# The first feed-forward layer, from a stage of its own into the recurrence stage

## What was changed

`phase_l1` no longer runs. Its 256 units are emitted inside `phase_p2`, one after each pair of heads (32 tiles x 8 pairs), with the PSUM tile `ps4` for both products of a unit. The weights of a panel, the output tile and the Silu tile have one buffer each. The panel of the next tile is loaded after the last unit of a tile.

```diff
+    def l1_load_panel(oc):
+        sm = "DG" if oc % 2 == 0 else "DH"
+        kb.emit("gpsimd", lambda e, oc=oc: e.dma_start(
+            out=l1_wbb[:, 0:1024], in_=io["w1t"][oc]),
+            waits=[("T", l1_state["mm_after"])], inc=sm)
+        v = kb.emit("gpsimd", lambda e, oc=oc: e.dma_start(
+            out=l1_wbb[:, 1024:2048], in_=io["w2t"][oc]), inc=sm)
+        l1_ldq.append((sm, v))
...
+    def l1_emit_unit():
+        u = l1_u[0]
...
+        oc, tt = u // 8, u % 8
+        t0 = tt * 512
+        w1 = ([l1_ldq[oc]] if tt == 0 else []) + W(fr["psG"])
+        for dc in range(8):
+            kb.emit("tensor", lambda e, dc=dc, t0=t0, first=(dc == 0): e.matmul(
+                ps4[:, 0:512], l1_wbb[:, dc * 128: dc * 128 + 128],
+                xn[:, dc * T + t0: dc * T + t0 + 512], start=first, stop=(dc == 7)),
+                waits=(w1 if dc == 0 else []), inc=("T" if dc == 7 else None))
+        t1 = kb.cnt["T"]
+        for dc in range(8):
+            kb.emit("tensor", lambda e, dc=dc, t0=t0, first=(dc == 0): e.matmul(
+                ps4[:, 512:1024], l1_wbb[:, 1024 + dc * 128: 1024 + dc * 128 + 128],
+                xn[:, dc * T + t0: dc * T + t0 + 512], start=first, stop=(dc == 7)),
+                waits=(W(fr["psH"]) if dc == 0 else []), inc=("T" if dc == 7 else None))
+        t2 = kb.cnt["T"]
+        kb.emit("scalar", lambda e, oc=oc: e.activation(
+            l1_tsl[:], ps4[:, 0:512], AF.Silu, scale=l1_s1[:, oc:oc + 1]),
+            waits=[("T", t1), ("V", l1_state["ts"])]
...
+        kb.emit("vector", lambda e, oc=oc: e.scalar_tensor_tensor(
+            l1_hsb[:], ps4[:, 512:1024], l1_s2[:, oc:oc + 1],
+            l1_tsl[:], op0=ALU.mult, op1=ALU.mult),
+            waits=[("T", t2), ("A", a1), ("DS", l1_state["st"])]
...
+        kb.emit("scalar", lambda e, oc=oc, t0=t0: e.dma_start(
+            out=io["h_dram"][oc, :, t0:t0 + 512], in_=l1_hsb[:]),
+            waits=[("V", v1)], inc="DS")
...
+        if tt == 7:
+            l1_state["mm_after"] = kb.cnt["T"]
+            if oc + 1 < 32:
+                l1_load_panel(oc + 1)
...
                 for l, h in lanes:
                     frl[l]["bX"] = [("A", frl[l]["axw"])]
+                if P2_HEADS is None and P2_TSEC >= 5:
+                    l1_emit_unit()
...
-def build_program(phases=("p0", "l1", "p2", "l2", "l3", "fin"), expose=(), p2_nseg=NSEG):
+def build_program(phases=("p0", "p2", "l2", "l3", "fin"), expose=(), p2_nseg=NSEG):
```

More of the change, by code:

```diff
@@ L439, in phase_p2 @@
     ps4 = kb.ps("p2_ps4", (128, 1024), stack=pstk)
+    l1_s1 = L("p2l1_s1", [128, 32], F32)
+    l1_s2 = L("p2l1_s2", [128, 32], F32)
+    l1_wbb = L("p2l1_wbb", [128, 2 * 1024], BF16)
+    l1_hsb = L("p2l1_h", [128, 512], BF16)
+    l1_tsl = L("p2l1_t", [128, 512], BF16)
     for dc in range(8):
@@ L477, in W @@
         return out
+    kb.emit("scalar", lambda e: e.dma_start(out=l1_s1[:], in_=io["s1"][:]), inc="DS")
+    kb.emit("scalar", lambda e: e.dma_start(out=l1_s2[:], in_=io["s2"][:]), inc="DS")
+    l1_sc_ds = kb.cnt["DS"]
+    l1_ldq = []
+    l1_state = {"mm_after": 0, "st": 0, "ts": 0}
+    def l1_load_panel(oc):
[6 more added lines that the diff above has]
+        l1_ldq.append((sm, v))
@@ new lines, in phase_p2 @@
+    l1_load_panel(0)
+    l1_u = [0]
+    def l1_emit_unit():
+        u = l1_u[0]
+        if u >= 256:
+            return
+        l1_u[0] = u + 1
+        oc, tt = u // 8, u % 8
[16 more added lines that the diff above has]
+            waits=[("T", t1), ("V", l1_state["ts"])]
+            + ([("DS", l1_sc_ds)] if u == 0 else []), inc="A")
+        a1 = kb.cnt["A"]
+        fr["psG"] = [("A", a1)]
+        kb.emit("vector", lambda e, oc=oc: e.scalar_tensor_tensor(
+            l1_hsb[:], ps4[:, 512:1024], l1_s2[:, oc:oc + 1],
+            l1_tsl[:], op0=ALU.mult, op1=ALU.mult),
+            waits=[("T", t2), ("A", a1), ("DS", l1_state["st"])]
+            + ([("DS", l1_sc_ds)] if u == 0 else []), inc="V")
+        v1 = kb.cnt["V"]
+        fr["psH"] = [("V", v1)]
+        l1_state["ts"] = v1
+        kb.emit("scalar", lambda e, oc=oc, t0=t0: e.dma_start(
+            out=io["h_dram"][oc, :, t0:t0 + 512], in_=l1_hsb[:]),
+            waits=[("V", v1)], inc="DS")
+        l1_state["st"] = kb.cnt["DS"]
+        if tt == 7:
+            l1_state["mm_after"] = kb.cnt["T"]
+            if oc + 1 < 32:
+                l1_load_panel(oc + 1)
@@ L892, in phase_p2 @@
         fr["osg"] = [("DS", kb.cnt["DS"])]
+    while l1_u[0] < 256:
+        l1_emit_unit()
     env["p2_done"] = True
```

## The computation

```python
# x: (8, 4096, 1024)
xn = layernorm(x)
# attention, per head, step by step along the tokens
S = S * exp(gk_t)
sab = a_t @ S
S = S + k_t * (sab + v_t)
o_t = q_t @ S
...
# feed-forward
h = silu(xn @ w1.T * s1) * (xn @ w2.T * s2)      # 1024 -> 4096
h = gelu(h @ h1.T * sh1)                         # 4096 -> 4096
h = gelu(h @ h2.T * sh2)                         # 4096 -> 4096
y = x + attention(xn) + h @ w3.T * s3            # 4096 -> 1024
```

## Baseline

| | before |
|---|---|
| time, median of 3 | 12692.6 us (12674.43 to 13043.13) |
| the profiled execution's own time | 12734.99 us |
| its span on the profiled core | 12733.4 us |
| TensorE busy | 8402.2 us (66%) |
| ScalarE busy | 2912.4 us (23%) |
| VectorE busy | 2440.1 us (19%) |
| mean granted TensorE clock, core 5 | 0.706 |
| TensorE busy, 2000 to 7600 us (recurrence) | 2604.80 of 5600 us, granted clock 0.53 |

### One profiled run, no edit

How to read it: one execution, slowest core, us unless ns; L and a number is a source line. 1 busy time by engine, 2 the same in 40 slices (tenths; PEclk the granted TensorE clock), 3 DMA queues, 4 the chain that set the end, 5 groups by cost and what they waited for, 6 DMA issues and landing times.

```text
span 12733.4 us, 180763 instructions; the slowest of 8 cores (12663.9 to 12733.4 us)
## 1 busy us (share of the span) xinstructions
PE 8402.2 (66%) x55296; PEld 4238.9 (33%) x55296; DVE 2440.1 (19%) x7011; ACT 2912.4 (23%) x8972; POOL 252.2 (2%) x479
## 2 busy tenths in 40 slices
PE   2998444444444444444444446997997997998667
PEld 0443223232222323223232233443443443443223
DVE  5221222222222322222222220000000000000222
ACT  1111333333333333333333331100000000000000
POOL 0000000000000000000000000000000000000110
PEclk6999555555555555555555558987888998998778
DMA  1223000000000000000000003223223223223321
GB/s 54 58 57 66 8 8 8 8 8 8 5 11 8 5 11 5 11 8 5 11 5 11 5 8 97 57 50 89 49 50 97 55 59 98 55 56 72 98 85 59
DMA packets 355159, 482.24 MB, mean 38 GB/s; under 512 B 162705, under 2 KB 277394, under 8 KB 336850
## 3 DMA queue, kind: packets, MB, share of 16 engines
q0 software_dynamic: 45040, 201.91, 8.3%
q10 hardware_dynamic: 177122, 235.20, 5.7%
q1 hardware_dynamic: 132096, 33.56, 1.4%
HBM read 479.50 MB, written 125.83 MB: 48 GB/s over the span
## 4 chain that ended last, share of the span: by engine, by line
PE 60%; DVE 12%; issue 11%; ACT 9%; DMA 4%; ACTq 2%; DVEq 1%; another core or an unknown queue 0%; POOL 0%; SPq 0%; POOLq 0%
PE lh_ps0h1t L943 8%; PE lh_ps1h1t L943 8%; PE lh_ps0h2t L943 7%; PE lh_ps1h2t L943 7%; PE p_px L775 6%; PE psl_a L367 3%; PE psl_b L372 3%; PE f_pF L1064 3%; PE p_ps L484 3%; DVE p_pow L762 3%; ACT p_sumb L817 2%; DMA p_fmp<-p_pack 2%; DVE p_S L866 1%; ACTq L933 1%; PE f_pW L1070 1%
## 5 line engine op out<-in xcount | busy, mean ns | idle before, releaser
L943 PE MATMUL lh_ps0h1t<-lh_hblkh1t,lh_wbbh1t 128*128 128x512 bf16 x4096 | 1000.6, 407 | 144.2 <-DMA lh_hblkh1t<-h_dram 144.2
L943 PE MATMUL lh_ps0h2t<-lh_hblkh2t,lh_wbbh2t 128*128 128x512 bf16 x4096 | 922.8, 384 | 141.3 <-DMA lh_hblkh2t<-g_dram 141.3
L943 PE MATMUL lh_ps1h1t<-lh_hblkh1t,lh_wbbh1t 128*128 128x512 bf16 x4096 | 995.9, 406 | 0.0
L943 PE MATMUL lh_ps1h2t<-lh_hblkh2t,lh_wbbh2t 128*128 128x512 bf16 x4096 | 918.8, 383 | 0.0
L775 PE MATMUL p_px<-p_xw,p_pow 64*64 64x128 bf16 x2560 | 403.8, 297 | 773.3 <-DVE p_pow L762 753.0
L1030 DVE TENSOR_SCALAR f_stats<-f_pS 1x512 f32<-1x512 f32 x8 | 5.4, 679 | 4302.7 <-DMA f_g2b<-h_dram 4127.9
L943 PEld LDWEIGHTS lh_ps0h1t<-lh_hblkh1t,lh_wbbh1t 128*128 128x128 bf16 x4096 | 422.7, 103 | 700.4 <-issue 449.4
L943 PEld LDWEIGHTS lh_ps0h2t<-lh_hblkh2t,lh_wbbh2t 128*128 128x128 bf16 x4096 | 404.9, 99 | 638.4 <-issue 190.5
L783 ACT CAST p_xw<-p_px 128x128 bf16<-128x128 f32 x1280 | 340.5, 266 | 1165.5 <-PE p_px L775 1165.5
L943 PEld LDWEIGHTS lh_ps1h1t<-lh_hblkh1t,lh_wbbh1t 128*128 128x128 bf16 x4096 | 422.0, 103 | 552.4 <-issue 297.3
L762 DVE CAST p_pow<-p_pg 128x128 bf16<-128x128 f32 x1280 | 373.0, 291 | 1141.5 <-PE p_pg4b L754 1132.0
(11 more groups left out here) (205 smaller groups left out, 13125.8 us busy)
## 6 DMA issues: line engine op xcount, KB each, us to landing
lh_wbbh1t<-h1t POOLq DMA_DIRECT2D x64, 1024.0 KB, 9.2
lh_wbbh2t<-h2t POOLq DMA_DIRECT2D x64, 1024.0 KB, 8.3
h_dram<-l_h ACTq DMA_DIRECT2D x256, 128.0 KB
lh_hblkh1t<-h_dram ACTq DMA_DIRECT2D x64, 512.0 KB
g_dram<-lh_gouth1t ACTq DMA_DIRECT2D x256, 128.0 KB
lh_hblkh2t<-g_dram ACTq DMA_DIRECT2D x64, 512.0 KB
h_dram<-lh_gouth2t ACTq DMA_DIRECT2D x256, 128.0 KB
f_g2b<-h_dram POOLq DMA_DIRECT2D x256, 128.0 KB, 5.4
```

The source lines that it names most:

```text
L943: kb.emit("tensor", lambda e, dc=dc, b=b, pb=pb, ts=ts, TT=TT, first=(dc == 0): e.matmul(psb[pb][:, :], wbb[:, b * 4096 + dc * 128:b * 409 ...
```

## Measured

Run time went up by 4.0%.

The changed kernel is slower: 13130.88 us (median of 10 runs, 13050.84 to 13692.26) against 12698.02 us for the kernel before (10 runs, 12526.32 to 13212.24). Executions in which part of the cores ran at a lower granted clock, and the kernel some per cent longer, are left out of every ratio in this document. The ratio is 1.0401, with a 95% interval of 1.0337 to 1.0464. The profiled execution has a span of 13205.0 us, against 12733.4 us.

The account below looks back on a forecast made before the run. It took each unit to stand whole in TensorE's in-order queue between pairs, on the path: 1485 - 130 - 80 - 900 = +375 us, hence 13050 us, range 11800 to 13400; slower by over 2%, 0.58.

Parts of the forecast that it names:

- The removed stage: Dense first-layer stage: 4096 products take about 890 us, with some waits for panels about 900 us, which the change removes.
- The unit: 16 products between two pairs of heads, begun at half clock: 5.8 us each, 256 x 5.8 = 1485 us added.
- The hidden part: Gap of about 1.1 us between a pair's last product and the next pair's mask: hides little of a unit.
- What the faster clock gives back: Faster clock lasting after units: 0.5 us per pair, 130 us, and 2.5 us per tile's projections, 80 us, saved.
- The forecast stage: Net change of the removed dense stage and the lengthened recurrence stage together: +375 us.
- The strongest way to the other side: In the pairs, units keep the clock at 1.0 throughout: near 11800 us; chance of faster by over 2%, 0.3.

## Review

### Why the prediction was right, and which term was off

**The direction and the cause were right.** The forecast was 13050 us, slower, in a range of 11800 to 13400; measured were 13131 us. The main cause of the slowdown is that a unit of the feed-forward layer (16 matmuls of 128x512) stands as one block in TensorE's in-order queue between two pairs of heads, where no wait hides it, and that it starts there at half clock. It lengthens the pair from 18.1 to 23.9 us and the tile of eight pairs from 200.3 to 245.0 us, 5.6 us a unit, while the stage that was removed had spent 896/256 = 3.5 us on each. Three runs show it. With the same units moved together behind the eighth pair, where the clock rises once a tile, a tile took 229.6 us, 3.7 us a unit, and on the profiled cores the recurrence stage ended 46 us later than in the kernel before. With the 16 matmuls of a unit spread over the waits of the pair, and its VectorE product and store behind the masks, a tile took 215.2 us, 1.9 us a unit, and the kernel ran at 0.957 of the time of the kernel before (interval 0.9325 to 0.9814). With the product and the store moved alone, the tile stayed at 244.5 us; the matmuls spread without that move were not run. So the block is the cause, and the clock sets its price: with the units in a row, mostly at full clock, the move is about level; started at half clock after each pair it loses 1431 - 896 = 535 us; and only where the matmuls fall into waits does it win.

**The removed stage** was put at 900 us, from 0.217 us for each of 4096 products. It was 896 us on that core, by the first transposing DMA. The rate was read on a core with a granted clock of 0.99 in the stage. Four of the eight cores had 0.81 there in the same execution, and the stage took 1072 to 1076 us on them, 4.2 us a unit, which the forecast did not look at.

**The unit** was put at 5.8 us: about 4 us at half clock, the rest at full clock, as the projections had shown the clock to rise. These figures by themselves give less: 4 us at 0.43 us are 9.3 products, the other 6.7 at 0.217 us take 1.5 us, 5.5 us together. It takes 5.6 us in the chain, with the clock rising at 4018.2, about 4 us after its start. The Trainium skill, "TensorE: Matmul & The Clock Gate", Part 1, has the default as the half clock and activity as what releases it; the trace agrees, with 0.50 before every unit and 1.00 at its end.

**The hidden part** was argued to be small, since only about 1.1 us lie between a pair's last product and the mask with which VectorE begins the next pair, and the unit's VectorE product of 0.75 us comes ahead of that mask. It was nothing: 1.17 us still lie between the unit's end and the mask, 0.76 us of it that product. Yet the product is as good as harmless, for a reason that the prediction did not see. With the product out of the way the unit began 0.8 us earlier against a clock rise that did not move, and ran 0.3 us longer; the first power step lost most of the rest.

**What the faster clock gives back** was the term that was off. It was put at 0.5 us in each pair and 2.5 us in each tile's projections, -130 and -80 us. The projections, from their start to the next tile's first mask, went from 50.2 to 48.1 us in the tiles looked at, about 70 us in all, near the forecast. The pair got nothing net: 18.1 + 5.6 is 23.7, and 23.9 was measured. The clock does stay at 1.00 until 4025, 4 us past the mask, but a power step is a chain of a VectorE copy, an issue and products. In the changed kernel at full clock (start us, length us, what):

```profile
4022.92 0.30 DVE p_pow L828
...
4023.47 0.24 PE p_px L841 x2
...
4024.45 0.30 DVE p_pow L828
```

In the kernel before, at half clock:

```profile
4163.74 0.30 DVE p_pow L762
...
4164.28 0.32 PE p_px L775 x2
...
4165.30 0.30 DVE p_pow L762
```

The two products took 0.24 us instead of 0.32, and from one copy to the next it was 1.53 us instead of 1.56. The forecast stage was +375 us and the measured one +534. The pairs account for about 180 us of that, 256 x 0.2 = 51 us more instead of 130 us less, and the projections for 10; the unit, 0.2 us shorter than forecast, took some 50 us back.

**That the time came out nearer than the stage is luck.** The kernel's time was missed by 81 us and the stage, on the profiled cores, by 159 us. The forecast left all other stages as they were, but the medians of the kernels differ by only 433 us, and nothing in the forecast stood for that difference. The fastest executions differ by 524.5 us.

**The strongest way to the other side**, that one unit per pair keeps the clock up and the time falls to 11800 us, did not happen: the clock was back at 0.50 in the middle of each pair.

### What to carry to other kernels

Before dense work is moved into a latency-bound stage, ask which wait each of its instructions will stand in. Here TensorE was idle for more than half of the recurrence, and a block of 16 matmuls between two dependent steps still cost its full 5.6 us: the next pair's first product began at 4019.71 us, where the last one of the block ended. Cut the block to the length of the waits and put a piece into each; here that was worth 30 us of the 245 us tile, and the full clock without the cut, with the units of a tile in a row, was worth half of that.

### What the hardware showed that was not expected

The rise of the clock does not keep a fixed distance from the start of a burst. In one tile of the changed kernel the rises come at 4113.7, 4137.6, 4161.5 and 4185.4 us, one in each pair, 23.9 us apart. With the VectorE product moved behind the masks they are 23.9 us apart as well (and at the same marks, to 0.1 us, in the tile looked at), though the way from unit to mask is 0.8 us shorter there. The unit begins that much earlier before its rise: 4.8 us in the pair looked at, against 4.1. Over the 256 units of a core the median is 4.9 to 5.0 us with the product moved and 4.0 to 4.1 us without, on the six cores whose first matmuls are recorded in both traces. The pair keeps the beat of the rises and gives the shortening back as time at the lower clock: an estimate from 0.43 us a product at half clock and 0.217 us at full clock is that a start 1 us earlier lengthens the unit by 0.5 us. The Trainium skill, "TensorE: Matmul & The Clock Gate", Part 1, says that the gate's observation runs freely and that the point of the rise therefore varies with where a burst begins; the two distances from start to rise, about 4.1 and 4.8 us, agree with that. That the pair is held to this beat rests on these two kernels; no run varied the length of the pair in steps to see where it lets go.

The kernel with the unit's matmuls spread over the waits is the fastest measured here, and its clock stood at 0.50 through the pairs that were looked at. From 420 to 7000 us its mean granted clock is 0.53, against 0.63 in the changed kernel, and its tile takes 215.2 us against 245.0. A lower granted clock in a profile is then no sign of a slower stage.

In the profiled execution of the kernel before, the dense first stage ran at 0.99 on the core shown and at 0.81 on core 2, with the same instructions, and took 896 us and 1074 us. A stage length that is read on one core of a kernel on all eight is not that of all eight.
